# A Mamba, mixture-of-experts and attention block on one core: expert weights and normalisations moved to ScalarE, combining by summed transposes

## Chip, cores and metric

The kernel runs on one core of one Trainium2 chip. The metric is the time of one execution in device microseconds (us). TensorE (PE in the rows, PEld for its weight loads), VectorE (DVE), ScalarE (ACT), GpSimd (POOL) and SyncE (SP, which issues the DMAs) each run their own instruction queue in order and wait for each other through semaphores.

## The reference, cut

```python
x = x + ssm(ctx, z=layernorm(x))          # per batch: conv, silu, softplus, a 16-state scan, gate
x = x + moe(layernorm(x))                 # per token: router, top 2 of 8 experts, project, RMS norm
x = x + layernorm(x) @ attention.T        # attention = softmax(q k^T) of the context
x = x + lowrank(layernorm(x))             # 8 weighted low-rank products
...
def moe(x):
    logits = x @ router_w + router_b
    topk_vals, topk_idx = top_k(logits, 2); topk_w = softmax(topk_vals)
    full_w = sum(one_hot(topk_idx, 8) * topk_w[..., None], axis=-2)
    h = einsum('td,edf->etf', x, expert_w) + expert_b
    combined = einsum('etf,te->tf', silu(h), full_w)
    y = x + combined @ proj_w + proj_b
    return norm_w * (y / sqrt(mean(y * y) + 1e-6))
def scan(delta, u, B, C):                 # state (256 channels x 16) over 256 steps
    state = state * exp(delta * A) + (delta * u) * B
    y = sum(state * C)
```

There are 4 batches of 256 tokens, width 256, and 8 experts of 256x256. All is float32.

## The kernel before

The work has two kinds of piece. A **batch** piece (b = 0 to 3) is one step of the state-space part for 256 tokens. A **unit** piece (j = 0 to 7) is one step of everything behind it for 128 tokens; units 2b and 2b+1 belong to batch b.

A batch goes: convolution on TensorE (`xc`), silu (`uth`, `uhalf` on ScalarE, `u` on VectorE), the small products `dtBC` and `dt`, softplus (`sp_abs`, `sp_pos`, `sp_exp`, `sp_log` on ScalarE, `delta` on VectorE), the normalised x `zn` transposed to the gate (`zT`, `zth`, `gate`), and then for each of the 16 states n: `dA` = exp on ScalarE into PSUM, `dBu` on GpSimd, the `scan` on VectorE, the product with C (`g`, into the tile hC) on VectorE, and `gT`, four transposes on TensorE that accumulate in PSUM. The tiles dA, dBu and hC have two buffers each: step n+2 of ScalarE waits for `g` of step n, and step n+2 of GpSimd for `scan` of step n. The rows of B and C are written to DRAM (`BC_rows`) and read back to all partitions in four parts per batch (`BC`).

A unit goes: `xn1` (first LayerNorm), transposed and split in a high and a low float32r part (`xh`, `xl`), `logit`, the top two and their weights (`top`, `gap`, `gexp`, `gden` to `whalf`, a 128x8 tile), and four chunks c of two experts each: `expert` on TensorE into one of two PSUM banks hE, tanh on ScalarE (`silu`), (tanh + 1) * h on VectorE (`eg`). The sum over the experts is `combT`: TensorE multiplies each 128x128 piece of `eg` with a diagonal matrix of that expert's weights. GpSimd makes these eight diagonals (`wdiag`). Then come `proj`, `yv`, the RMS norm (`yss`, `yve`, `yrms`, `ynw`), `x2`, the second LayerNorm (`a_stats`, `a_mv`, `a_ve`, `a_rstd`, `xn2`), `xn2T`, the attention product `xm`, `x3`, the third LayerNorm (`xn3`), `h1`, `lg2`, `vx`, `avx`, `avxT`, `o` and `xout`.

Nothing chooses an order at run time. The table `WHEN` gives each piece its place in its engine's instruction order, one number per batch or unit, and `run` writes the pieces out in that order. In the rows a tile has the name of its buffer: eth, eg, wdiag, avx and avxT are parts of ew_raw, pP, pA, pB, hE, yT and dA are PSUM banks, x is x1, x2 or x3, xn is xn1, xn2 or xn3, and h is h1. L908 is the helper `mm` of nearly all matmuls.

## Time and profile before

| | |
|---|---|
| median of 3 runs | 283.02 us (281.72 to 285.43) |
| the profiled execution | 280.89 us, span 279.1 us |
| mean granted TensorE clock | 0.933 |
| busy: TensorE | 238.9 us, 86% of the span |
| busy: VectorE | 223.0 us, 80% |
| busy: GpSimd | 152.5 us, 55% |
| busy: ScalarE | 149.4 us, 54% |

The span is the time from the first to the last instruction; 1.8 us of the execution lie outside it. The busy shares are means over a program whose parts have different limits, so the stretches have to be read one by one. A granted clock of 1.00 is 2.4 GHz, and 0.50 is 1.2 GHz.

### The profile page before, as it was taken

To read this page: it belongs to the slowest core of one execution; us is meant where nothing else is said; L and a number is where in the kernel's file an instruction comes from. 1 tells how busy PE (TensorE), PEld (TensorE's weight loads), DVE (VectorE), ACT (ScalarE), POOL (GpSimd) and SP (SyncE) were. 2 spreads that over 40 slices of the span, in tenths; PEclk is the share of its full clock that TensorE was granted. 3 is DMA by queue.
4 is the path that set the end of the run, shared out by engine and by line. 5 is a ranking of instruction groups with operands and counts; after the bars stand their busy time and mean duration, and the time that the engine had idled before them with its cause. 6 is when DMAs were issued, how large, how long until landed. Compare 5 with 4: busy or idle time off the path is not lost.

```text
span 279.1 us, 4324 instructions
## 1 busy us (share of the span) xinstructions
PE 238.9 (86%) x1324; PEld 193.7 (69%) x1324; DVE 223.0 (80%) x472; ACT 149.4 (54%) x414; POOL 152.5 (55%) x183
## 2 busy tenths in 40 slices
...
GB/s 263 369 124 382 94 119 354 137 0 113 39 255 353 2 4 0 0 67 312 230 0 2 1 152 19 20 0 4 0 19 4 1 0 21 0 0 21 19 0 39
DMA packets 7526, 24.70 MB, mean 89 GB/s; under 512 B 1224, under 2 KB 2896, under 8 KB 7120
## 3 DMA queue, kind: packets, MB, share of 16 engines
...
## 4 chain that ended last, share of the span: by engine, by line
PE 33%; DVE 13%; issue 4%; ACT 2%; POOL 0%; POOLq 0%; DVEq 0%; ACTq 0%
PE hE L908 10%; PE pB L908 6%; DVE dA L783 5%; PE pA L908 5%; PE pP L908 5%; PE dA L908 4%; PE yT L989 2%; DVE hC L796 2%; DVE ew_raw L713 1%; PE pB L996 1%; DVE ew_raw L890 1%; PE dA L996 1%; PE pA L996 1%; DVE gap L828 0%; ACT L559 0%
## 5 line engine op out<-in xcount | busy, mean ns | idle before, releaser
L458 POOL TENSOR_TENSOR dBu<-du,Brep 128x512 f32<-128x512 f32 x64 | 84.2, 1323 | 31.2 <-DVE dA L783 29.3
L783 DVE TENSOR_TENSOR_SCAN dA<-dA,dBu 128x512 f32<-128x512 f32 x64 | 77.4, 1219 | 2.8 <-ACT dA L599 2.6
L599 ACT ACTIVATE dA<-delta,negA_n 128x256 f32<-128x256 f32 (+1 forms) x128 | 55.1, 463 | 0.0
L989 PE MATMUL yT<-early_sb,hC 128*128 128x128 f32 x256 | 41.7, 301 | 5.5 <-DVE hC L796 5.2
L796 DVE TENSOR_TENSOR hC<-dA,Crep 128x512 f32<-128x512 f32 x64 | 42.8, 680 | 1.8 <-PE yT L989 1.4
L989 PEld LDWEIGHTS yT<-early_sb,hC 128*128 128x128 f32 x256 | 33.4, 155 | 13.5 <-DVE hC L796 9.9
L597 ACT ACTIVATE dA<-zero 128x1 f32<-128x1 f32 x64 | 10.9, 170 | 38.0 <-DVE hC L796 38.0
L908 PE MATMUL hE<-ew_hi,xh 128*128 128x512 f32 x64 | 27.4, 428 | 0.6 <-DVE logit L822 0.5
L607 ACT ACTIVATE ew_raw<-hE 128x512 f32<-128x512 f32 x32 | 19.0, 592 | 15.5 <-PE hE L908 15.5
L713 DVE SCALAR_TENSOR_TENSOR ew_raw<-ew_raw,hE 128x512 f32<-128x512 f32 x32 | 21.5, 677 | 5.7 <-ACT ew_raw L607 5.6
L908 PE MATMUL hE<-ew_lo,xh 128*128 128x512 f32 x64 | 25.3, 395 | 0.0
L908 PE MATMUL hE<-ew_hi,xl 128*128 128x512 f32 x64 | 25.2, 394 | 0.0
L908 PE MATMUL pA<-ew_raw 128*128 128x128 f32 x192 | 23.8, 275 | 0.0
L908 PEld LDWEIGHTS pA<-ew_raw 128*128 128x128 f32 x192 | 22.8, 192 | 0.2
L908 PE MATMUL pP<-ctx,early_sb 128*128 128x256 f32 x64 | 17.5, 434 | 5.4 <-DVE gate L755 3.8
L908 PEld LDWEIGHTS pP<-ctx,early_sb 128*128 128x128 f32 x64 | 13.9, 224 | 8.5 <-DVE gate L755 4.2
L500 POOL TENSOR_TENSOR ew_raw<-early_sb,whalf 128x1024 f32<-128x1024 f32 x8 | 15.3, 1907 | 0.2
L908 PEld LDWEIGHTS hE<-ew_hi,xh 128*128 128x128 f32 x64 | 12.1, 189 | 4.1 <-DVE ew_raw L713 1.7
L434 POOL TENSOR_TENSOR brstd<-bve,neg_half 128x1 f32<-128x1 f32 x8 | 4.5, 557 | 18.4 <-DVE bve L705 18.4
L908 PEld LDWEIGHTS hE<-ew_lo,xh 128*128 128x128 f32 x64 | 12.0, 188 | 2.9
L908 PEld LDWEIGHTS hE<-ew_hi,xl 128*128 128x128 f32 x64 | 12.1, 189 | 1.8
L908 PE MATMUL hE<-eb_rows,ones2r 128*128 128x512 f32 x32 | 12.6, 395 | 0.0
...
## 6 DMA issues: line engine op xcount, KB each, us to landing
...
late_sb<-late SPq DMA_DIRECT2D x1, 1950.0 KB, 10.2
...
```

What stands on the lines that cost most here:

```text
L434: nc.gpsimd.tensor_tensor(dst, src, neg_half[:, 0:src.shape[-1]], ALU.pow).then_inc(done.sem, 1)
L458: nc.gpsimd.tensor_tensor(dBu[:, n % 2], du[:, b % 2], rows(Brep, b, n).unsqueeze(1).to_broadcast([P, H, L]), ALU.mult).then_inc(dBu_done. ...
L500: nc.gpsimd.tensor_tensor(wdiag[:, :, :], ident.unsqueeze(1).to_broadcast([P, E, P]), whalf[:, j % 2, :].unsqueeze(2).to_broadcast([P, E, ...
L597: fn(dA[n % 2][:, L:L + 1], zero[:, :], ACT.Copy)
L599: i = fn(halves(dA[n % 2][:, :])[:, h, h:], delta[:, b % 2, h, h:], ACT.Exp, scale=negA_n[:, h * DS + n:h * DS + n + 1])
L607: fn(eth[:, c], hE[(c + 1) % 2][:, :], ACT.Tanh, scale=0.5).then_inc(eth_done.sem, 1)
L713: v.scalar_tensor_tensor(eg[:, c], eth[:, c], 1.0, hE[(c + 1) % 2][:, :], ALU.add, ALU.mult).then_inc(eg_done.sem, 1)
L783: v.tensor_tensor_scan(out=dA[n % 2][:, :], data0=dA[n % 2][:, :], data1=dBu[:, n % 2].rearrange("p h l -> p (h l)"), initial=0.0, op0=ALU ...
L796: v.tensor_tensor(hC[:, n % 2], halves(dA[n % 2][:, :]), rows(Crep, b, n).unsqueeze(1).to_broadcast([P, H, L]), ALU.mult).then_inc(g_done. ...
L908: return nc.tensor.matmul(out_, lhsT, rhs, start=first, stop=last, **kw)
L989: i = nc.tensor.matmul(halves(yT[:, :])[:, k, h * P:(h + 1) * P], hC[:, n % 2, h, k * P:(k + 1) * P], ident, is_transpose=True, start=Fals ...
L996: last = nc.tensor.transpose(dst[:, h * P:(h + 1) * P], src[:, h * P:(h + 1) * P], ident)
```

## The change

1. **Expert weights.** ScalarE adds two 128x256 ACTIVATEs to each of the 32 chunks (4 chunks of 8 units). They turn tanh into w * tanh + w with the token's weight as scale and bias, so `silu` of a unit now waits for `whalf`. `eg` is then a plain product.
2. **Sums on GpSimd.** `wdiag` is gone. `esum` adds chunks 0, 1 and 2 with two 128x512 additions per unit.
3. **Combining.** `combT` is no longer 16 matmuls with diagonals but 8 transposes that accumulate in PSUM: four of esum, four of the last chunk.
4. **Normalisations.** `zn`, `xn1` and `xn3` move from VectorE to ScalarE as rstd * x + shift; GpSimd makes each shift (-mean * rstd) after each rstd.
5. **Second LayerNorm folded.** `xn2` is gone. TensorE transposes x2 itself; GpSimd makes x2c = x2 + shift, and x3 = product * rstd + x2c. The rows of the attention sum to one, so this gives the same x3.
6. **norm_w.** GpSimd makes ynw = y * norm_w, and `x2` becomes ynw * yrms + x1.
7. **Order.** All tables of WHEN are new, and the semaphores of the B and C parts are kept for even and odd batches apart. On the DMA queue `late` (the second half of the constants) moves behind the second batch's `BC_rows`.

```diff
-        "BC": ((2, 8, 14, 19), (4, 9, 15, 20), (6, 11, 16, 21), (7, 13, 18, 23)), "late": ((3,),),
+        "BC": ((2, 8, 14, 19), (3, 9, 15, 20), (4, 10, 16, 21), (6, 11, 17, 24)), "late": ((7,),),
...
+            def shift(dst, mean, rstd):
+                return nc.gpsimd.tensor_scalar(dst, mean, rstd, -1.0, ALU.mult, ALU.mult)
...
-                    wait(pool, wdiag_done, j - 2)
+                    wait(pool, eth_done, j - 2)
                     nc.gpsimd.tensor_tensor(whalf[:, j % 2, :], pick0[:, :], pick1[:, :], ALU.add).then_inc(whalf_done.sem, 1)
-                if (j := at("wdiag")) is not None:
-
-                    if j == 0:
-                        pool.wait_ge(experts_split, PIECES)
-                    wait(pool, whalf_done, j)
-                    wait(pool, combT_mm, j - 1)
-                    nc.gpsimd.tensor_tensor(wdiag[:, :, :], ident.unsqueeze(1).to_broadcast([P, E, P]),
-                                            whalf[:, j % 2, :].unsqueeze(2).to_broadcast([P, E, P]), ALU.mult).then_inc(wdiag_done.sem, 1)
+                for c in range(1, CHUNKS - 1):
+                    if (j := at("esum", c - 1)) is None:
+                        continue
+                    wait(pool, eg_done, j, c + 1)
+                    if c == 1:
+                        wait(pool, combT_mm, j - 1)
+                        nc.gpsimd.tensor_tensor(esum, eg[:, 0], eg[:, 1], ALU.add).then_inc(esum_done.sem, 1)
+                    else:
+                        wait(pool, esum_done, j, c - 1)
+                        nc.gpsimd.tensor_tensor(esum, esum, eg[:, c], ALU.add).then_inc(esum_done.sem, 1)
+                if (j := at("ynw")) is not None:
+                    wait(pool, yv_done, j)
+                    wait(pool, x2_done, j - 1)
+                    nc.gpsimd.tensor_tensor(ynw[:, :], xn1b[:, j % 2], cst["norm_w"], ALU.mult).then_inc(ynw_done.sem, 1)
...
                     rsqrt(arstd[:, :], ave[:, :], a_ve, j, None, a_rstd)
+                    wait(pool, a_rstd, j)
+                    shift(ashift[:, :], amv[:, 0:1], arstd[:, :]).then_inc(a_shift.sem, 1)
+                    wait(pool, a_shift, j)
+                    nc.gpsimd.tensor_scalar(x2c[:, :], x2[:, :], 1.0, ashift[:, :], ALU.mult, ALU.add).then_inc(x2c_done.sem, 1)
...
                     fn(eth[:, c], hE[(c + 1) % 2][:, :], ACT.Tanh, scale=0.5).then_inc(eth_done.sem, 1)
+                    wait(act, eth_done, j, 2 * c + 1)
+                    wait(act, whalf_done, j)
+                    for k in range(2):
+                        w = whalf[:, j % 2, 2 * c + k:2 * c + k + 1]
+                        i = fn(eth[:, c, k * D:(k + 1) * D], eth[:, c, k * D:(k + 1) * D], ACT.Identity, scale=w, bias=w)
+                    i.then_inc(eth_done.sem, 1)
...
+                if (b := at("zn")) is not None:
+                    if b == 0:
+                        act.wait_ge(x_in, 16)
+                    wait(act, g_shift, b)
+                    wait(act, zT_done, b - 1)
+                    for h in range(H):
+                        i = fn(zn[:, h], xin[:, b, h], ACT.Identity, scale=grstd[:, h:h + 1], bias=gshift[:, h:h + 1])
+                    i.then_inc(zn_done.sem, 1)
...
             def weighted_silu(j, c):
-                wait(dve, eth_done, j, c + 1)
-                v.scalar_tensor_tensor(eg[:, c], eth[:, c], 1.0, hE[(c + 1) % 2][:, :], ALU.add, ALU.mult).then_inc(eg_done.sem, 1)
+                wait(dve, eth_done, j, 2 * c + 2)
+                v.tensor_tensor(eg[:, c], hE[(c + 1) % 2][:, :], eth[:, c], ALU.mult).then_inc(eg_done.sem, 1)
...
-                    v.tensor_tensor(x2[:, :], ynw[:, :], x1_of(j), ALU.add).then_inc(x2_done.sem, 1)
+                    v.scalar_tensor_tensor(x2[:, :], ynw[:, :], yrms[:, :], x1_of(j), ALU.mult, ALU.add).then_inc(x2_done.sem, 1)
...
-                    v.tensor_tensor(x3[:, j % 2], bank_a(j)[:, D:], x2[:, :], ALU.add).then_inc(x3_done.sem, 1)
+                    wait(dve, x2c_done, j)
+                    v.scalar_tensor_tensor(x3[:, j % 2], bank_a(j)[:, D:], arstd[:, :], x2c[:, :], ALU.mult, ALU.add).then_inc(x3_done.sem, 1)
...
-                    wait(pe, eg_done, j, c + 1)
                     for k in range(2):
                         for h in range(H):
-                            i = mm(bank_a(j)[:, h * P:(h + 1) * P], eg[:, c, k * D + h * P:k * D + (h + 1) * P], wdiag[:, 2 * c + k],
-                                   c == 0 and k == 0 and h == 0, c == CHUNKS - 1 and k == 1 and h == H - 1, skip_group_check=True)
+                            i = nc.tensor.matmul(bank_a(j)[:, h * P:(h + 1) * P], part[:, k * D + h * P:k * D + (h + 1) * P], ident, is_transpose=True,
+                                                 start=c == k == h == 0, stop=c == k == h == 1, skip_group_check=True)
```

What the new tables do to the instruction order is shown at three places. The first is ScalarE in the scan of batch 2, at the first expert chunks of unit 2; ew_raw<-hE is the tanh, ew_raw<-ew_raw,whalf the two new ACTIVATEs, dA the exponentials of one scan step. Before:

```order
L607 ACTIVATE ew_raw<-hE 128x512
L563 ACTIVATE uth<-pP 128x512
L597 ACTIVATE dA<-zero 128x1
L599 ACTIVATE dA<-delta,negA_n 128x256
L599 ACTIVATE dA<-delta,negA_n 128x255
L617 ACTIVATE gexp<-gap 128x1
L607 ACTIVATE ew_raw<-hE 128x512
L597 ACTIVATE dA<-zero 128x1
```

And after:

```order
L683 ACTIVATE xn2T<-pA 128x256
L633 ACTIVATE ew_raw<-hE 128x512
L638 ACTIVATE ew_raw<-ew_raw,whalf 128x256 x2
L622 ACTIVATE dA<-zero 128x1
L624 ACTIVATE dA<-delta,negA_n 128x256
L624 ACTIVATE dA<-delta,negA_n 128x255
L633 ACTIVATE ew_raw<-hE 128x512
L638 ACTIVATE ew_raw<-ew_raw,whalf 128x256 x2
L622 ACTIVATE dA<-zero 128x1
```

Between two scan steps ScalarE now has three ACTIVATEs per chunk where it had one, and gexp of the unit, which stood behind its second tanh, now stands ahead of its first (a few rows above the piece shown).

The second is TensorE at the combining of unit 1, in the scan of batch 2; pA<-ew_raw and pA<-early_sb,ew_raw are combT, yT<-early_sb,hC is gT. Before:

```order
L908 MATMUL pP<-u,early_sb 40x256 x2
L989 MATMUL yT<-early_sb,hC 128x128 x8
L908 MATMUL pA<-ew_raw 128x128 x16
L996 MATMUL hE<-early_sb,xn 128x128 x2
L908 MATMUL pP<-dtBC,dtp 128x256 x2
```

And after:

```order
L1018 MATMUL yT<-early_sb,hC 128x128 x4
L1076 MATMUL pA<-early_sb,ew_raw 128x128 x4
L1018 MATMUL yT<-early_sb,hC 128x128 x4
L1025 MATMUL hE<-early_sb,xn 128x128 x2
L1076 MATMUL pA<-early_sb,ew_raw 128x128 x4
L943 MATMUL pP<-early_sb,zn 128x128 x4
L937 MATMUL pA<-late_sb,combT 128x256 x2
```

The 16 matmuls in one block became two blocks of four transposes, with a scan step's transposes between them.

The third is the DMA queue in the first batch. Before:

```order
L401 DMA xin<-x 128x2048
L389 DMA BC_rows<-dtBC 32x256
L399 DMA Brep<-BC_rows 128x1024
L399 DMA Crep<-BC_rows 128x1024
L403 DMA late_sb<-late 128x3900
L404 DMA eb_raw<-expert_b 128x16
```

And after:

```order
L392 DMA BC_rows<-dtBC 32x256
L402 DMA Brep<-BC_rows 128x1024
L402 DMA Crep<-BC_rows 128x1024
L406 DMA late_sb<-late 128x3900
L407 DMA eb_raw<-expert_b 128x16
```

The two lists look alike, but the BC_rows at the head of the second is that of batch 1, where in the first it is that of batch 0: the constants in late_sb now wait for the second batch's dtBC.

## Rows read from the trace of the kernel before

**Rows 1.** By stretch: us, busy us (instructions) of PE, PEld, DVE, ACT, POOL; clock, DMA.

```profile
24.00:60.00 36.00, 22.43 (x88) 16.81 (x88) 31.82 (x44) 22.99 (x64) 22.17 (x17) 0.73 0.46 180
60.00:120.00 60.00, 49.32 (x273) 39.86 (x274) 58.45 (x107) 38.87 (x106) 43.69 (x47) 0.93 0.27 89
120.00:212.00 92.00, 90.50 (x565) 76.85 (x564) 87.62 (x186) 58.50 (x171) 64.23 (x76) 0.99 0.20 63
212.00:279.10 67.10, 61.91 (x353) 49.60 (x351) 33.88 (x111) 19.10 (x56) 17.81 (x31) 1.00 0.03 11
```

**Rows 2.** Chain that ended last, 198 to 208 us: start, us, engine, tile, line.

```profile
198.81 2.68 PE pA L908 x24
...
207.09 0.44 PE yT L989 x4
```

**Rows 3.** Groups by line, VectorE: busy us, mean ns of one, idle before.

```profile
L730 DVE TENSOR_SCALAR zn<-xin,gmv,grstd 128x256 f32<-128x256 f32 x8 | 5.4, 719 | 0.3 <-POOL grstd L434 0.3
...
L743 DVE SCALAR_TENSOR_TENSOR u<-uth,uhalf 128x512 f32<-128x512 f32 x4 | 3.8, 951 | 7.1 <-ACT uhalf L534 7.1
L848 DVE SCALAR_TENSOR_TENSOR ynw<-xn1b,yrms,late_sb 128x256 f32<-128x256 f32 x8 | 3.8, 474 | 0.2 <-POOL yrms L434 0.2
...
L709 DVE TENSOR_SCALAR xn<-x,mmv,mrstd 128x256 f32<-128x256 f32 x8 | 3.2, 399 | 1.5 <-POOL mrstd L434 1.4
```

**Rows 4.** In order of time, VectorE and GpSimd, 113 to 118 us.

```profile
113.78 3.24 DVE L730 TENSOR_SCALAR zn<-xin,gmv,grstd 128x256 f32<-128x256 f32 x2
...
114.92 1.96 POOL L500 TENSOR_TENSOR ew_raw<-early_sb,whalf 128x1024 f32<-128x1024 f32 x1
...
116.94 1.75 DVE L743 SCALAR_TENSOR_TENSOR u<-uth,uhalf 128x512 f32<-128x512 f32 x1
```

**Rows 5.** Groups by line, ScalarE.

```profile
L607 ACT ACTIVATE ew_raw<-hE 128x512 f32<-128x512 f32 x32 | 19.0, 592 | 15.5 <-PE hE L908 15.5
...
L597 ACT ACTIVATE dA<-zero 128x1 f32<-128x1 f32 x64 | 10.9, 170 | 38.0 <-DVE hC L796 38.0
...
L580 ACT ACTIVATE aexp<-aexp,arec 128x256 f32<-128x256 f32 x8 | 3.6, 503 | 0.3 <-DVE arec L776 0.3
```

**Rows 6.** Groups by line, GpSimd.

```profile
L458 POOL TENSOR_TENSOR dBu<-du,Brep 128x512 f32<-128x512 f32 x64 | 84.2, 1323 | 31.2 <-DVE dA L783 29.3 <-DMA Brep<-BC_rows 1.4
...
L477 POOL TENSOR_TENSOR xn1b<-xn,late_sb 128x256 f32<-128x256 f32 x8 | 5.1, 640 | 1.5 <-DVE xn L709 1.5
...
L482 POOL TENSOR_SCALAR gden<-gexp 128x1 f32<-128x1 f32 x8 | 2.0, 252 | 4.4 <-ACT gexp L617 4.4
```

**Rows 7.** In order of time, the first batch, 17 to 27 us.

```profile
17.48 0.84 ACT L545 ACTIVATE sp_abs<-pP,early_sb 128x256 f32<-128x256 f32 x2 [1.82 <-PE pP L908]
...
18.57 0.74 POOL L434 TENSOR_TENSOR grstd<-gve,neg_half 128x2 f32<-128x2 f32 x1 [15.51 <-DVE gve L725]
...
26.75 1.22 DVE L783 TENSOR_TENSOR_SCAN dA<-dA,dBu 128x512 f32<-128x512 f32 x1
```

**Rows 8.** DMA issue (KB, us to landing); then in order of time, 37 to 49.

```profile
late_sb<-late SPq DMA_DIRECT2D x1, 1950.0 KB, 10.2
...
37.48 0.32 SPq L389 DMA_DIRECT2D BC_rows<-dtBC  x1
...
41.92 4.11 POOL L458 TENSOR_TENSOR dBu<-du,Brep 128x512 f32<-128x512 f32 x3 [1.36 <-DMA Brep<-BC_rows]
...
46.59 2.04 PE L908 MATMUL pP<-ctx,late_sb 128*128 128x256 f32 x4 [2.75 <-DVE gate L755]
```

**Rows 9.** In order of time, the last unit, 259 to 264 us.

```profile
259.38 0.42 DVE L852 TENSOR_TENSOR x<-ynw,x 128x256 f32<-128x256 f32 x1
...
264.10 0.42 DVE L867 TENSOR_TENSOR x<-pP,x 128x256 f32<-128x256 f32 x1 [1.34 <-PE pP L908]
```

**Rows 10.** The view of rows 1 for two shorter stretches.

```profile
40.00:50.00 10.00, 6.22 (x24) 5.33 (x24) 8.47 (x13) 7.33 (x18) 6.14 (x5) 0.51 0.91 348
140.00:160.00 20.00, 19.85 (x123) 16.58 (x122) 19.89 (x36) 16.55 (x44) 15.32 (x16) 1.00 0.00 1
```

More of the change, by code:

```diff
@@ L298, in build @@
         brstd = sb("brstd", [P, 1])
-        xn2 = sb("xn2", [P, D])
+        bshift = sb("bshift", [P, 1])
+        x2c = sb("x2c", [P, D])
         xn2T = sb("xn2T", [P, H, P])
```

172 lines of the change are left out of this document (87 added, 85 removed), and 55 rows, old and new, of the table WHEN.

## The prediction

> **What bounds the kernel now.** The first view is busy time by stretch [rows 1]. From 24 to 60 us no engine is full, but VectorE is nearest (31.8 of 36 us): one batch alone runs there, a ring of ScalarE, VectorE and GpSimd. From 60 to 120 VectorE is full (58.5 of 60). From 120 to 212, where the last scans end, TensorE (90.5 of 92) and VectorE (87.6) are both nearly full. From 212 to the end TensorE alone is (61.9 of 67.1; the 5.2 us of idle lie in the last unit). ScalarE and GpSimd are never full: 58.5 and 64.2 of 92 us. The second view, the chain that ended last, says the same of the tail: behind 198 us it is TensorE work nearly without a break, and 2.68 us of it in one piece are 24 combining matmul records [rows 2]. So work taken from TensorE pays from 120 us on, work taken from VectorE before 212, and between the two only the smaller saving counts.
>
> **Combining (TensorE).** A float32 matmul is two records, so the 16 matmuls of a unit are 32; 24 take 2.68 us, which makes 3.57 us a unit. A transpose is one record, and four take 0.44 us [rows 2], so the eight new ones cost 0.88. Each unit saves 2.7 us of TensorE, 21.5 in all: 4 units in 120 to 212 (10.8), 3 behind it (8.1), one ahead of 120, where VectorE sets the pace.
>
> **Normalisations (VectorE).** xn1, xn2, xn3 cost 0.40 each (one group of them stands for the three), ynw 0.47. x2 becomes an instruction of ynw's form, 0.47 for 0.42, and so does x3 [rows 3, 9]; eg keeps its size. The eight instructions of zn take 5.4 us, of which one pair has 3.24 us, so the other three pairs take 0.72 each. That is 1.67 - 0.11 = 1.56 us a unit and 0.72 a batch. The long pair and the u behind it, 1.75 us where the other three u take 0.69 (3.8 us for four), ran while GpSimd ran wdiag [rows 3, 4]: 3.6 us lost, and both wdiag and zn leave. Ahead of 120: two xn1, one ynw, one xn2, three zn and the 3.6, together 7.4 us. From 120 to 212: four xn1 (1.6), three to four each of ynw, xn2 and xn3 (about 5), less 0.5: 6.2 us.
>
> **ScalarE.** A chunk gets two ACTIVATEs of 128x256 with pointer operands. The nearest row is the attention scaling, 0.50 us each, 0.45 in a row (3.6 us for 8) [rows 5]: 0.91 a chunk, 29 us in all, on top of a 0.59 us tanh. zn, xn1 and xn3 add about 11. ScalarE goes from 149 to about 190 us. From 120 to 212 it had 58.5 and gets 14 chunks (12.7) and 7 normalisations (3.2): 74.4 us. This is not on the path as long as the exponentials of the scan are in time: they waited 38 us for VectorE in all [rows 5], which is the cover. If it goes, each chunk costs VectorE a wait.
>
> **GpSimd.** It loses wdiag (1.9 us, 15.3 in all) and gains two sums a unit (a dBu took 1.32), ynw (xn1b took 0.64), x2c (one input: between the 0.25 of a tiny instruction and 0.64; I take 0.5, as it is as long as xn1b), and three shifts of 0.25, as gden [rows 4, 6]. That is 4.5 for 1.9 us a unit, so from 152 to about 175 us. It had 44 us of slack in 60 to 120 and 120 to 212 together [rows 1] and waited 29 us for the scans; I cost it at nothing. esum of chunks 0 to 2 is hidden behind the last chunk's matmuls and eg.
>
> **Order at the start.** sp_abs began at 17.48; now zn of batch 0 stands ahead of it on ScalarE and waits for grstd (ends 19.31) and two shifts, so sp_abs begins near 20.5, less what g_stats gains by its earlier place. Behind it are softplus, du and the first scan (26.75) [rows 7]. The scans of the first batch stand apart with waits between them (31.8 of 36 us), which takes up part of it: +1 us. On the DMA queue late_sb goes behind BC_rows of batch 1, issued at 37.48; with 10.2 us to landing it is there near 48.5, and the q product, which started at 46.59, needs it. Behind q on TensorE stand the scan's transposes, and VectorE's products wait for those: +1 us. In return the B part that held GpSimd for 1.36 us comes early [rows 8], which delayed no scan. Bounds for the start: 0 (the ring catches up) to +4 (both in full).
>
> **The last units.** x2 to x3 took 4.7 us [rows 9]. x2 is now transposed at once, and the chain of statistics, arstd, shift and x2c runs beside it; that gives back about 1 us of latency a unit. xn1 and xn3 cost one more hop, and the first tanh of a unit holds ScalarE until whalf is there: about as much the other way.
>
> **The sum**, against the profiled execution (280.9 us, of which 279.1 are the span). Start: +2. To 120 us: 7.4 us off VectorE, but in the first 60 us the ring is as much ScalarE's, so about half: -4. From 120 to 212: TensorE would need 90.5 - 10.8 = 79.7 us, and the new order also moves about 2.5 us of its work behind the scans; VectorE needs 87.6 - 6.2 + 1 (two pieces pulled ahead) = 82.4. VectorE is then the fuller one; at the share of 95% that it has now, 82.4 / 0.95 = 86.7 for 92: -5.3. The tail: 61.9 - 8.1 + 2.5 = 56.3 us of TensorE and 5.2 of idle for 67.1: -5.6, of which I give back 1 for longer hops: -4.6. Together -11.9: 269.0. The profiled run lies 2.1 us under the median of the three shown and 0.8 under their lowest; I carry half of that over: **270 us**.
>
> **A rule against it.** In this trace the granted clock stood at 0.93 and 0.99 in 60 to 212 us, with the scan's transposes among its matmuls, and at 0.51 from 40 to 50 us, where TensorE was busy for 6.2 of 10 us [rows 1, 10]. The Trainium skill ("TensorE: Matmul & The Clock Gate", Part 4: PE-mode transpose) says that transposes do not count as work that raises TensorE's clock in the way matmuls do. By that rule a change that turns 256 matmul records into 64 transposes could lower the clock; by the rows the clock holds. What it would cost is the fourth rival.
>
> **Rivals.** (1) *Both engines give all:* 257. Start 0, all of 7.4, then TensorE's limit, 79.7 - 2.5 = 77 us, at its share of 98%: 78.6 for 92, and the tail -5.6, less 2 for a scan end that comes too early to be used: 280.9 - 7.4 - 13.4 - 3.6 = 256.5. For it: both full engines are relieved at once. Against it: VectorE's 82.4 us don't fit in 78.6.
> (2) *ScalarE becomes a bound:* 275. In its fullest 20 us it did 83% (16.55 us) [rows 10]. 74.4 us at 83% are 89.6 for 92: -2.4; -2 ahead of 120, -3.5 in the tail, +2: 275. For it: its queue is in order, and it waits for other engines between most instructions.
> (3) *The scan ring waits behind the silu, slower:* A step's dA comes behind 0.59 + 0.91 us of one chunk. The ring has two buffers: scan 1.22 [rows 7], product about as u 0.69, ScalarE about 1.0 (0.17 and two exponentials of the size above) make 2.9 us, against 3.8 us of VectorE work for two steps, so 0.9 us is free. If each of the 22 chunks ahead of the scans' end costs VectorE 0.9 us (two chunks stand a step apart, as the order of unit 2 shows) and each of 5.5 units 1 us more for whalf behind a dBu on GpSimd, that is +25.3, against which stands VectorE's saved work ahead of 212, 7.4 + 6.2: 280.9 + 2 + 25.3 - 13.6 - 4.6 = 290. It turns slower than before from about 0.7 us a chunk. Against it: VectorE has other work than scans to fill a gap.
> (4) *The clock falls:* If 60 to 212 had the 0.73 of 24 to 60 us, TensorE's 124 us there would take 165, 13 over the 152 that there are, and the tail 56.3 / 0.73 + 5 = 82 for 67: 280.9 + 2 + 13 + 15 = 311. The rows speak against it: TensorE stays above 80% busy.
>
> **How the numbers follow.** Forecast 269 to 270: 0.50, its own range 264 to 275. Rival 1: 0.15. Rival 2: 0.22. Rival 3: 0.09. Rival 4: 0.04. The range leaves out rivals 3 and 4 and a little at each end: low 257 (start 0, both engines give all), high 281 (start +4, -1 to 120 us, -2 to 212, -2 in the tail). Two per cent, about what a measurement of this kernel can tell, puts the bounds at 277.4 and 288.7. Faster: nearly all of the forecast, rival 1 and two thirds of rival 2, 0.80. Same: the rest of rival 2, a rim of the forecast and a milder rival 3, 0.13. Slower: 0.07.
>
> **What would show it.** TensorE's busy time falls to near 217 us, VectorE's to near 205, ScalarE's rises to about 190, GpSimd's to about 175. The new ACTIVATEs take 0.5 us. The scans end near 203 us instead of 212. The first scan starts 1 to 3 us later, and the q product near 48 us. The forecast is wrong if VectorE waits for dA or eth for more than some 8 us in all (rivals 2 and 3), if the new sums on GpSimd stretch VectorE's instructions as wdiag did, if the clock in 60 to 212 us is under 0.9, or if GpSimd, in order, makes VectorE wait for dBu.

## The result, and the profile of the changed kernel

| | before | changed kernel |
|---|---|---|
| median of 4 runs | 283.21 us (281.72 to 285.43) | 266.39 us (266.06 to 266.81) |
| ratio, 95% interval | | 0.940 (0.934 to 0.947) |
| profiled execution, span | 280.89, 279.1 us | 266.69, 264.9 us |
| busy: TensorE, VectorE | 238.9, 223.0 us | 224.3, 208.6 us |
| busy: ScalarE, GpSimd | 149.4, 152.5 us | 191.6, 173.8 us |

The change makes the kernel 6.0% faster. The forecast was 270 us, with 257 to 281 as its range.

First the view by stretch of the changed kernel (columns as in [rows 1]; the last two rows answer to [rows 10]):

```profile
24.00:60.00 36.00, 21.84 (x84) 15.72 (x84) 32.53 (x42) 25.85 (x65) 23.25 (x20) 0.74 0.69 263
60.00:120.00 60.00, 52.03 (x251) 40.66 (x252) 56.61 (x101) 50.99 (x136) 46.41 (x55) 0.86 0.22 72
120.00:212.00 92.00, 87.53 (x515) 72.02 (x516) 87.12 (x193) 80.86 (x220) 77.91 (x109) 1.00 0.15 51
212.00:264.90 52.90, 47.54 (x236) 35.48 (x235) 22.76 (x72) 27.14 (x69) 20.40 (x41) 0.99 0.04 13
...
40.00:50.00 10.00, 5.23 (x27) 3.79 (x25) 8.93 (x11) 9.72 (x23) 7.48 (x8) 0.79 0.99 343
...
140.00:160.00 20.00, 17.92 (x102) 15.07 (x103) 19.89 (x40) 18.68 (x51) 18.06 (x25) 1.00 0.02 7
```

The same clock times now cut other work, since the program runs ahead of before. A cut at a fixed instruction is better: VectorE's gated y, which ends the scans of a batch (line 803 before, 840 now). It starts in batches 0 to 3 at

| | y(0) | y(1) | y(2) | y(3) | end of span |
|---|---|---|---|---|---|
| before | 66.68 | 111.07 | 159.02 | 213.35 | 279.1 |
| changed | 68.30 | 111.56 | 157.86 | 202.81 | 264.9 |

So y(0) is 1.6 us later; from y(0) to y(1) 1.1 us are gained, from y(1) to y(3) **11.0 us** (102.3 to 91.2), and behind y(3) 3.7 us (65.8 to 62.1). The stretch from y(1) to y(3), called the middle below, read by the same view, of before and of the changed kernel:

```profile
111.07:213.35 102.28, 98.10 (x606) 82.36 (x604) 97.51 (x197) 62.98 (x184) 70.96 (x86) 0.98 0.18 57
```

```profile
111.56:202.81 91.25, 87.01 (x503) 70.67 (x501) 89.86 (x186) 84.37 (x228) 79.52 (x107) 1.00 0.14 50
```

Before, TensorE (96%) and VectorE (95%) led and the two others stood at 62% and 69%. Now VectorE is busy for 98.5% of the middle, TensorE for 95%, ScalarE for 92% and GpSimd for 87%: all four are nearly full. The chain that ended last, 198 to 208 us, answers to [rows 2] (start, us, engine, tile, line):

```profile
198.30 1.62 PE hE L937 x7
199.92 1.73 PE pB L937 x8
201.65 0.25 PE pA L1025 x2
201.90 0.88 PE yT L1018 x8
...
203.26 1.64 PE hE L937 x7
...
204.92 0.61 ACT ew_raw L633
```

The 2.68 us piece of 24 combining records is gone, and the chain now passes through ScalarE too. Groups by line of VectorE, ScalarE and GpSimd, for [rows 3, 5, 6]:

```profile
L885 DVE SCALAR_TENSOR_TENSOR x<-ynw,yrms,x 128x256 f32<-128x256 f32 x8 | 3.8, 475 | 0.1
...
L783 DVE SCALAR_TENSOR_TENSOR u<-uth,uhalf 128x512 f32<-128x512 f32 x4 | 3.8, 946 | 1.2 <-ACT uhalf L559 1.2
```

```profile
L638 ACT ACTIVATE ew_raw<-ew_raw,whalf 128x256 f32<-128x256 f32 x64 | 35.0, 593 | 6.2 <-POOL whalf L506 5.3
L633 ACT ACTIVATE ew_raw<-hE 128x512 f32<-128x512 f32 x32 | 18.6, 583 | 2.3 <-PE hE L937 2.3
L622 ACT ACTIVATE dA<-zero 128x1 f32<-128x1 f32 x64 | 10.5, 164 | 12.7 <-DVE hC L833 11.5 <-DVE delta L788 0.8
```

```profile
L468 POOL TENSOR_TENSOR dBu<-du,Brep 128x512 f32<-128x512 f32 x64 | 82.4, 1297 | 16.5 <-DVE dA L820 16.2
L513 POOL TENSOR_TENSOR ew_raw<-ew_raw 128x512 f32<-128x512 f32 x8 | 10.7, 1340 | 5.2 <-DVE ew_raw L758 5.2
...
L520 POOL TENSOR_TENSOR ynw<-xn1b,late_sb 128x256 f32<-128x256 f32 x8 | 5.1, 642 | 0.0
...
L530 POOL TENSOR_SCALAR x2c<-x,ashift 128x256 f32<-128x256 f32 x8 | 3.9, 483 | 0.8
```

The exponentials' wait for VectorE, the slack of ScalarE, shrank from 38.0 to 11.5 us, and GpSimd's wait for the scans from 29.3 to 16.2. The new ACTIVATEs cost 0.59 us each, not 0.50. Of VectorE's own waits (engine, line and releaser: us in total, times, longest) the two longest groups are these. All of the first, for the weighted tanh, lies behind y(3); the second is one wait at the start; in the middle only 0.3 us are recorded.

```profile
DVE ew_raw L758 <- ACT ew_raw L638: 10.2, 6, 3.5
...
DVE ew_hi L799 <- DMA ew_raw<-experts: 5.9, 1, 5.9
```

### The profile page after: what moved, and what is told of

The parts are those of the page before. It is cut to its first block, busy times and chain, and to the rows that moved or that the text cites. A ratio compares the mean times of both kernels' runs of the same rounds, so it can differ in the third digit from the quotient of the medians.

```text
span 264.9 us, 4112 instructions
## 1 busy us (share of the span) xinstructions
PE 224.3 (85%) x1132; PEld 175.0 (66%) x1132; DVE 208.6 (79%) x432; ACT 191.6 (72%) x502; POOL 173.8 (66%) x239
## 4 chain that ended last, share of the span: by engine, by line
ACT 26%; DVE 25%; PE 21%; issue 15%; POOL 8%; DMA 3%; DVEq 0%; POOLq 0%; ACTq 0%; SPq 0%
DVE dA L820 8%; ACT dA L624 7%; PE pP L937 5%; DVE hC L833 5%; PE hE L937 5%; ACT ew_raw L638 3%; PE dA L937 3%; DMA ctx<-ctxT 3%; PE pB L937 2%; ACT ew_raw L633 2%; ACT L584 2%; PE yT L1018 2%; POOL dBu L468 1%; PE pB L1025 1%; DVE ew_raw L758 1%
## 5 line engine op out<-in xcount | busy, mean ns | idle before, releaser
L468 POOL TENSOR_TENSOR dBu<-du,Brep 128x512 f32<-128x512 f32 x64 | 82.4, 1297 | 16.5 <-DVE dA L820 16.2
L1018 PE MATMUL yT<-early_sb,hC 128*128 128x128 f32 x256 | 43.3, 302 | 12.6 <-DVE hC L833 12.5
L1018 PEld LDWEIGHTS yT<-early_sb,hC 128*128 128x128 f32 x256 | 33.0, 154 | 22.9 <-DVE hC L833 17.2
L638 ACT ACTIVATE ew_raw<-ew_raw,whalf 128x256 f32<-128x256 f32 x64 | 35.0, 593 | 6.2 <-POOL whalf L506 5.3
L758 DVE TENSOR_TENSOR ew_raw<-hE,ew_raw 128x512 f32<-128x512 f32 x32 | 21.9, 684 | 10.6 <-ACT ew_raw L638 10.2
L937 PE MATMUL hE<-ew_hi,xh 128*128 128x512 f32 x64 | 28.0, 437 | 1.3 <-DVE ew_raw L758 1.0
L937 PE MATMUL hE<-ew_hi,xl 128*128 128x512 f32 x64 | 25.6, 400 | 0.0
L937 PE MATMUL pP<-ctx,early_sb 128*128 128x256 f32 x64 | 19.7, 475 | 3.7 <-DMA ctx<-ctxT 2.3
L937 PEld LDWEIGHTS pP<-ctx,early_sb 128*128 128x128 f32 x64 | 15.4, 247 | 7.5 <-DMA ctx<-ctxT 2.7
L622 ACT ACTIVATE dA<-zero 128x1 f32<-128x1 f32 x64 | 10.5, 164 | 12.7 <-DVE hC L833 11.5
L437 POOL TENSOR_TENSOR grstd<-gve,neg_half 128x2 f32<-128x2 f32 x4 | 3.1, 786 | 16.9 <-DVE gve L770 16.9
L513 POOL TENSOR_TENSOR ew_raw<-ew_raw 128x512 f32<-128x512 f32 x8 | 10.7, 1340 | 5.2 <-DVE ew_raw L758 5.2
L937 PEld LDWEIGHTS hE<-ew_hi,xl 128*128 128x128 f32 x64 | 12.4, 193 | 1.8
L937 PE MATMUL pB<-late_sb,ew_raw 128*128 128x256 f32 x48 | 11.6, 385 | 0.0
## 6 DMA issues: line engine op xcount, KB each, us to landing
ew_raw<-experts SPq DMA_DIRECT2D x1, 2048.0 KB, 10.5
```

What stands on the lines that cost most here:

```text
L468: nc.gpsimd.tensor_tensor(dBu[:, n % 2], du[:, b % 2], rows(Brep, b, n).unsqueeze(1).to_broadcast([P, H, L]), ALU.mult).then_inc(dBu_done. ...
L513: nc.gpsimd.tensor_tensor(esum, eg[:, 0], eg[:, 1], ALU.add).then_inc(esum_done.sem, 1)
L622: fn(dA[n % 2][:, L:L + 1], zero[:, :], ACT.Copy)
L638: i = fn(eth[:, c, k * D:(k + 1) * D], eth[:, c, k * D:(k + 1) * D], ACT.Identity, scale=w, bias=w)
L758: v.tensor_tensor(eg[:, c], hE[(c + 1) % 2][:, :], eth[:, c], ALU.mult).then_inc(eg_done.sem, 1)
L937: return nc.tensor.matmul(out_, lhsT, rhs, start=first, stop=last, **kw)
```

## The experiments

Each kernel is the changed one with one edit. Times are medians of 4 runs (10 for e1_matmuls and e2_norms_vector). Ratios are against the kernel before. There were three occasions: e0, e1, e2 and e7; then e4, e6, e9 and e10, on another chip; then e11 to e14. The medians of the kernel before were 281.6, 281.8 and 283.2 us on them, so a difference of a microsecond between medians of two occasions says nothing. The spans and the starts of y come from one profiled execution each. The middle repeats well: 91.19 to 91.32 us in four kernels that do the same work there (changed, e0, e6, e11). The stretch from y(0) to y(1) does not: 41.5 to 44.1 us in the same four.

| run | median us | ratio, 95% interval | span | y(0) to y(1) | middle | behind y(3) |
|---|---|---|---|---|---|---|
| e0_same | 264.78 | 0.939 (0.927 to 0.951) | 264.1 | 43.0 | 91.2 | 62.0 |
| e1_matmuls | 284.72 | 1.010 (1.006 to 1.014) | 283.0 | 45.1 | 100.4 | 70.1 |
| e2_norms_vector | 283.15 | 1.008 (1.004 to 1.012) | 281.2 | 45.9 | 101.7 | 66.1 |
| e7_no_sums | 269.34 | 0.957 (0.948 to 0.966) | 266.0 | 41.5 | 92.1 | 64.5 |
| e4_weigh_last | 286.43 | 1.015 (1.010 to 1.020) | 285.9 | 45.5 | 102.8 | 71.5 |
| e6_late_early | 265.93 | 0.942 (0.935 to 0.949) | 264.4 | 44.1 | 91.3 | 62.1 |
| e9_two_products | 265.06 | 0.935 (0.928 to 0.942) | 263.9 | 44.4 | 91.4 | 61.3 |
| e10_half_g | 265.00 | 0.942 (0.937 to 0.948) | 261.2 | 41.3 | 90.9 | 62.2 |
| e12_half_weights | 263.98 | 0.933 (0.926 to 0.939) | 262.2 | 43.0 | 90.7 | 60.5 |
| e13_both_less | 259.92 | 0.920 (0.913 to 0.926) | 256.8 | 40.3 | 89.6 | 60.5 |
| e11_start | 264.59 | 0.937 (0.930 to 0.944) | 262.7 | 41.5 | 91.2 | 62.1 |
| e14_product_vector | 269.04 | 0.950 (0.943 to 0.956) | 267.8 | 44.6 | 92.9 | 63.2 |

### The changed kernel again

> The changed kernel itself, unchanged, as the yardstick for the runs beside it. Every theory: 266.4 us, within 0.5.

264.78 us, span 264.1, 1.6 us under what was expected. This is the base of the differences below.

### Combining by matmuls again

The weights stay on ScalarE and the sums on GpSimd; only TensorE's part goes back to 16 matmuls a unit.

```diff
-  4 transposes of esum, 4 of eg[:, 3], accumulating
+  for m in ((0, 1, 2), (3,))[c]:   # chunks behind each of the two waits
+      for k in range(2):
+          for h in range(H):
+              i = mm(bank_a(j)[:, h * P:(h + 1) * P], eg[:, m, k * D + h * P:...], ident, ...)
```

> The changed kernel with TensorE's saving alone undone: the combining is again 16 float32 matmuls a unit (with the identity as the second operand, over the four weighted chunks), while GpSimd still makes its sums and everything still waits for them. TensorE gets 2.7 us a unit back, 21.5 in all. Theory A (TensorE's relief gave the gain of the last batch and of the tail, 9.5 and 3.6 us of the 14.2): most of it goes, 278 to 281 us. Rival B (VectorE's relief gave what was won up to the end of the scans): only the tail gets longer, some 6 us, 272.

284.72 us, above every number expected: the gain is gone whole. TensorE's busy time rises by 19.0 us (225.8 to 244.8) and the span by 18.9. The middle:

```profile
112.55:212.90 100.35, 97.32 (x599) 81.68 (x597) 90.25 (x187) 84.67 (x228) 79.40 (x107) 1.00 0.15 46
```

VectorE's work is as it was (90.25); TensorE's went from 87.0 to 97.3 at the same clock of 1.00, and the stretch follows it (+9.2) at 97% busy, close to the 96% of the kernel before. Of the 10.3 us that TensorE has more here, 9.2 count: all but its small margin in the changed kernel.

### xn1, xn3 and the norm_w product back on VectorE

```diff
-  act: xn1 = Identity(x1, scale=mrstd, bias=mshift); xn3 likewise
+  dve: v.tensor_scalar(xn1, x1, mmv[:, 0:1], mrstd, ALU.subtract, ALU.mult); xn3 likewise
-  pool: ynw = xn1b * norm_w;  dve: x2 = ynw * yrms + x1
+  dve: ynw = xn1b * yrms * norm_w;  dve: x2 = ynw + x1
```

> The changed kernel with most of VectorE's saving undone: xn1 and xn3 back on VectorE in their old form (they leave ScalarE), the norm_w product back on VectorE (it leaves GpSimd). VectorE gets about 9.7 us more, ScalarE 9.5 us less, GpSimd 5 us less; the shifts are still made. Theory A (TensorE's relief gave most): +2 to +3, 269. Rival B (VectorE sets the pace up to the end of the scans): two thirds of the 9.7 lie there, 273. Rival C (ScalarE, now 72% busy, has become the bound): faster, 262.

283.15 us, 18 above the base and far above the expected numbers. VectorE's busy time grew by 9.8 us (209.5 to 219.3), the span by 17.1. The middle:

```profile
113.50:215.15 101.65, 90.40 (x504) 71.88 (x502) 95.69 (x198) 81.59 (x219) 77.59 (x103) 0.98 0.14 45
```

The middle is 10.5 us longer: 5.9 us of it are VectorE's added work, 4.6 are gaps that it didn't have (5.96 idle against 1.4). VectorE's waits in the middle by releaser show where they come from. First the base, where there is one line only, then this kernel:

```profile
DVE hC L833 <- issue: 0.3, 1, 0.3
```

```profile
DVE dA L807 <- ACT dA L620: 2.5, 2, 1.8
DVE hC L820 <- PE yT L1017: 0.9, 1, 0.9
DVE xn L842 <- POOL mrstd L437: 0.9, 1, 0.9
DVE dA L807 <- POOL dBu L468: 0.6, 1, 0.6
```

VectorE stands in its queue for mrstd of GpSimd, and ScalarE stands in its own for what VectorE makes later (3.6 us for hC there), and then VectorE waits for the exponentials. Where xn1 and xn3 stand in VectorE's order here was chosen by hand, once; another order might lose less. The granted clock differs too: 0.83 for 0.92 between y(0) and y(1), which took 2.9 us longer, and 0.98 for 1.00 in the middle, where TensorE did the same work in 90.4 us for 87.0. How much is the waits' and how much the clock's is not separated. So the 17 us are an upper price of the work that was put back.

### The norm_w product alone back on VectorE

The last two lines of the diff above.

> The changed kernel with the norm_w product alone back on VectorE (5.4 us more on VectorE, 2.7 of them between y(1) and y(3); 5.1 less on GpSimd), without the two normalisations whose return cost 17 us together with it. Theory V (each microsecond of VectorE counts once): the stretch becomes 94, the whole 268 to 271. Theory W (most of the 17 us came from VectorE waiting in order for mrstd and brstd of GpSimd, and for what follows from that): 265.5 to 267.5 here.

269.04 us. The span grows by 3.7 us for 3.8 us more VectorE work (209.5 to 213.3), and the middle by 1.7 for 1.8 (89.8 to 91.6 busy). In the middle that is **one for one**: an engine that is 98.5% busy sets the pace. That the whole span agrees as well is luck: 1.6 us of its 3.7 lie between y(0) and y(1), where VectorE's work is unchanged (40.3 us in both) and the granted clock was 0.85 for 0.92, and behind y(3) 2.0 us more work cost 1.2. Compared with this kernel, e2_norms_vector is 13.4 us of span longer for 6.0 us of VectorE work, so the extra waits come with xn1 and xn3.

### No sums on GpSimd, 16 transposes

```diff
-  esum = eg[0] + eg[1] + eg[2] on GpSimd; transposes of esum and eg[3]
+  transposes of eg[0], eg[1], eg[2], eg[3], all accumulating in PSUM
```

> The changed kernel without GpSimd's sums: the combining is 16 transposes a unit, four of each chunk, that accumulate in PSUM. TensorE gets 0.88 us a unit more (7.0 in all), GpSimd 2.6 us a unit less (20.9). Theory A (TensorE bound in the last batch and the tail): about 4 us slower, 270 to 271. Rival D (the sums cost waits: TensorE for the sums, GpSimd's queue, VectorE beside GpSimd): 264 to 266.

269.34 us. GpSimd's busy time falls by 19.5 us (to 153.8), TensorE's rises by 3.4 (to 229.2). Relief of GpSimd brings nothing that outweighs this: the middle grows by 0.9, the time behind y(3) by 2.5, which is what TensorE is given there (56.5 to 59.0 busy). It is not a test of GpSimd alone, since TensorE's added work stands against the relief.

### The weight last

```diff
-  act: eth = w * tanh + w (two ACTIVATEs, scale and bias); dve: eg = h * eth
+  dve: eg = (tanh + 1) * h
+  act: eg = w * eg (two ACTIVATEs, scale alone), in slots of its own behind it
```

> The changed kernel with the weight applied last: ScalarE only evaluates the tanh, VectorE makes eg = (tanh + 1) * h in one pass straight from the bank, and ScalarE then scales eg by the weight in place (scale pointer only). 64 ACTIVATEs of 0.59 us become 64 of 0.50 (-5.8 us on ScalarE), the tanh no longer waits for the router's weights, and the expert banks come free earlier. The changed kernel took 264.8 us on this chip, with the gated y of batches 1 and 3 91.2 us apart, in which VectorE was busy 89.8, TensorE 87.0 and ScalarE 84.4. Theory V (VectorE sets the middle, TensorE the tail): those 91.2 stay within 0.5, the tail gains up to 3 us where VectorE waits 10.2 us for the weighted tanh: 262 to 265. Theory S (ScalarE shares the bound in the middle): 2 to 3 us more there: 258 to 261. If the weighting queues behind other work on ScalarE, the sums and transposes start later: 267 or more.

286.43 us, 21.7 above the base, although ScalarE is busy for 5.6 us less and no engine has more instructions. This was meant as a better version, and both theories with a gain were wrong about it; the expectation's third case (the weighting queues, 267 or more) came, 19 us above its bound. Its waits (as above):

```profile
POOL ew_raw L514 <- ACT ew_raw L641: 20.0, 8, 5.1
...
ACT ew_raw L641 <- DVE ew_raw L764: 15.7, 10, 2.9
ACT dA L623 <- DVE hC L839: 13.8, 16, 3.0
POOL gden L496 <- ACT gexp L669: 12.9, 6, 5.5
...
PEld pA L1082 <- POOL ew_raw L517: 11.8, 5, 3.1
```

A chunk now goes TensorE, ScalarE, VectorE, ScalarE, GpSimd, TensorE. ScalarE's queue stands for 15.7 us until VectorE has made eg. GpSimd stands behind that for 20 us with its first sums (5.2 in the base). TensorE stands behind GpSimd with the transposes (10.3 us, in the base 1.8). Every one of these is an in-order queue with the scan's work behind the waiting instruction. The order of the changed kernel, with both ScalarE steps next to each other, has one crossing less. The middle and the stretch behind y(3):

```profile
111.66:214.42 102.76, 92.09 (x504) 74.73 (x502) 90.30 (x187) 79.93 (x226) 78.39 (x106) 0.95 0.13 45
...
214.42:285.90 71.48, 60.99 (x291) 47.15 (x291) 28.37 (x93) 31.05 (x84) 27.34 (x51) 0.93 0.04 12
```

VectorE has its old 90.3 us of work and now stands idle for 12.5 us in the middle, 7.0 of them for GpSimd (4.0 for dBu, 3.0 for x2c). That is how the stop reaches it. A second thing differs that the waits don't show: the granted clock is 0.95 and 0.93 in these stretches, 1.00 in the base, and TensorE is busy for 5.1 and 4.5 us more with the same instructions. So the 22 us are the price of this order with the clock that came with it; the two were not separated. The new step was put right behind the tanh of the next chunk; no other placing was tried.

### Relief of single engines

Three kernels leave work out on one engine, one on two.

```diff
-  for a, w in (xh, ew_hi), (xl, ew_hi), (xh, ew_lo)
+  for a, w in (xh, ew_hi), (xh, ew_lo)                       # e9_two_products: TensorE
-  hC[:, n % 2] = dA * C
+  hC[:, n % 2, 0:1] = dA[0:1] * C, for odd n of batches 1-3   # e10_half_g: VectorE
-  for k in range(2): weighting ACTIVATE
+  for k in range(1): weighting ACTIVATE                      # e12_half_weights: ScalarE
```

> The changed kernel without one of the three partial products of the expert layer (low half of the activations times high half of the weights is left out, so the output lacks that correction): 64 matmuls of 0.40 us, 25.6 us off TensorE (3.2 per unit), nothing else changed. Theory V (VectorE is the bound between y of batch 1 and y of batch 3, 89.8 busy of 91.2 us): that stretch shrinks by 0.5 us at most although TensorE's work in it falls by 13 us; the 62 us after it shrink by up to 8: 256 to 261 in all. Theory T (TensorE sets it, as VectorE's busy time contains stretched instructions): the stretch falls to 84 to 87 us and the whole to 248 to 253.

> The changed kernel with the products of the scan output and C on half of the columns for every other state of batches 1 to 3 (128x256 in place of 128x512; the other half keeps older values, so that part of the output is not computed): 24 instructions shorter by 0.34 us, 8.2 us off VectorE, 2.7 per batch, nothing else changed. Theory V (VectorE is the bound from y(1) to y(3)): the 91.2 us fall by 3 to 5, until TensorE's 87.0 stand in the way, and the time to y(1) by up to 2.5: 258 to 261 in all. Theory T (TensorE is): the 91.2 fall by less than 1.5, 263 to 265.

> The changed kernel with the weight applied to one of the two experts of a chunk only (32 of the 64 weighting ACTIVATEs of 0.59 us left out, so the second expert's part is wrong in the output): 19 us off ScalarE, 9.4 of them between y(1) and y(3), nothing off the other engines. The half_g run took VectorE to 86.8 us in a stretch that stayed at 90.9, so something beside it sets the same pace. Theory C (ScalarE, 84.4 us busy plus 5.6 us of its waits for GpSimd's weights and shifts, shares the bound with VectorE): alone this relief leaves the stretch at 90 to 91, since VectorE's 89.8 remain, and the whole at 262 to 265. Theory S (ScalarE alone set it): the stretch falls to 86 to 88, the whole to 255 to 259.

> Both reliefs in one kernel: half of the weighting ACTIVATEs left out (19 us off ScalarE) and the products with C on half of the columns for every other state of batches 1 to 3 (8.2 us off VectorE); neither part of the output is complete. Theory C (the two engines share the bound): together they give what neither gave alone, the stretch y(1) to y(3) falls from 91 to 87.5 to 88.5, where TensorE's 87.0 stand, and the whole to 255 to 259. If GpSimd's chain of products and sums (79.4 busy, its waits in series) is the other bound, nothing more than the half_g run: the stretch 90 to 91, the whole 261 to 265.

The middle of the four, in that order:

```profile
111.26:202.65 91.39, 82.47 (x469) 65.50 (x467) 89.82 (x187) 84.23 (x228) 79.23 (x107) 0.98 0.16 50
```

```profile
108.16:199.03 90.87, 87.06 (x502) 70.56 (x500) 86.75 (x186) 84.35 (x228) 79.20 (x107) 1.00 0.16 51
```

```profile
111.04:201.72 90.68, 86.73 (x504) 70.89 (x502) 89.48 (x187) 76.39 (x209) 79.51 (x107) 1.00 0.16 51
```

```profile
106.76:196.31 89.55, 86.70 (x505) 71.00 (x503) 85.41 (x187) 76.31 (x209) 79.18 (x107) 1.00 0.16 51
```

TensorE relieved by 4.5 us: nothing (91.4). The expectation had counted 13 us, 0.40 us a matmul from its group; busy time fell by 4.5 only. The main reason is that the records of matmuls in a row overlap: behind y(3), at a clock of 1.00 in both, 18 matmuls fewer are 3.2 us less, 0.18 each. In the middle the clock was 0.98 for 1.00 as well, which takes back some of the relief. The kernel as a whole (265.1 us) lies above both expectations. VectorE relieved by 3.1 us: 0.3, where theory V had 3 to 5; V is wrong as a statement about relief. ScalarE relieved by 8.0: 0.5. VectorE by 4.4 and ScalarE by 8.0 together: 1.6, more than the sum of the two but short of the 2.7 to 3.7 of theory C, and by now TensorE is at 97%. So no single one of these three bounds the middle any more; GpSimd alone was not relieved. Work added to VectorE, or to TensorE above its margin, lengthens it about one for one; work taken away shortens it by a tenth of that or less on one engine, and by 1.6 for 12.4 us on two. Ahead of y(1), where VectorE leads with a wide margin (40.3 us of 43.0, the next at 36), its relief may count for more: there e10_half_g took 1.7 us less with 1.8 us less work. That isn't shown, since e7_no_sums and e11_start took 41.5 us there too, with VectorE's work unchanged. The combined kernel at 259.9 us shows the size of what could be had: 4.9 us by the medians, for 6.8 us less on VectorE and 14.2 less on ScalarE. By the spans it is 7.3, of which 2.7 lie between y(0) and y(1), at a clock of 0.98 for 0.92.

Behind y(3) the same: 8.0 us more TensorE (64.5 for 56.5) cost 8.1, 3.2 us less (53.3) brought 0.8. There half of the weighting ACTIVATEs is worth most, 1.5 us, as VectorE waits for them (10.2 us in the base, 7.7 with half).

### The start

```diff
-  "zn": ((2, 13, 32, 76),)   "late": ((7,),)
+  "zn": ((5.5, 13, 32, 76),) "late": ((2.5,),)   # e11_start; e6_late_early has the second alone
```

> The changed kernel with the load of late_sb issued directly behind the first pair of row broadcasts of batch 0 and ahead of the rest. The prediction had put the later product q of batch 0 down to this load (it landed 11.0 us after its issue at 40.1, and q ran at 52.2). If the load held it: q near 46 to 48, and nothing else until 68 us changes, 264 to 265.5. If q is held by what is ahead of it on its engines (the gate at 51.1 to 51.8): q stays at 52 and the time too. Rival on the other side: the rest of batch 0's rows then come behind the 11 us load and the first scans wait, 266 to 269.

> The changed kernel with two edits of its start: the normalisation zn of batch 0 stands behind the last of the delta steps on ScalarE, so sp_abs no longer waits behind it (it waited for GpSimd's gshift until 19.96 us, and sp_abs came at 20.96 against 17.5 before), and late_sb is loaded directly behind the first pair of row broadcasts. By the chain of the start the first scan comes 1.0 to 2.5 us earlier than at 30.5 and the whole follows by that: 262.5 to 264.5. Rival: the gain is swallowed by 68 us, since the gate of batch 0 (which then waits for zn) or the row broadcasts set y(0): 264.5 to 266.5.

265.93 and 264.59 us, both inside the 263.5 to 267.3 us of the base's own runs. In the order of time, base and e6_late_early:

```profile
39.01 0.43 SPq L406 DMA_DIRECT2D late_sb<-late  x1
...
50.68 0.68 DVE L792 SCALAR_TENSOR_TENSOR gate<-uth,pP 128x512 f32<-128x512 f32 x1
...
51.73 1.91 PE L937 MATMUL pP<-ctx,late_sb 128*128 128x256 f32 x4
```

```profile
49.71 0.68 DVE L791 SCALAR_TENSOR_TENSOR gate<-uth,pP 128x512 f32<-128x512 f32 x1
...
50.76 1.91 PE L936 MATMUL pP<-ctx,late_sb 128*128 128x256 f32 x4
```

With late_sb issued at 18.67 us and there 10.0 us later, q still starts 1.05 us behind the start of the gate product, as in the base. So the load does not hold q; it follows the gate. In e11_start sp_abs no longer stands behind zn, and starts at 19.02 us instead of 19.89; but VectorE casts expert weights (ew_hi) ahead of the first scan, and that starts at 30.10 against 29.40. So the detour of zn costs nothing that a plain reordering gets back. Up to y(1) this kernel is 1.5 us ahead, all of it behind y(0), with the granted clock at 0.94 between y(0) and y(1) (see below). No version was found that does the whole computation and is measurably faster than the changed kernel. Unfolding the second LayerNorm alone was not tried.

## Why the prediction was right, and where it was not

**What bounds the kernel** held: both full engines had to be relieved. Putting back TensorE's part alone loses all of the gain (284.7 us). Putting back VectorE's part alone does so too (283.2 us), but there the order and the clock have a share. By the one-for-one of e14_product_vector its 9.8 us of work would alone give about 275 us, which is an estimate (264.8 + 9.8).

**TensorE** was priced at 2.7 us a unit: the return to matmuls costs 19.0 us of busy time for 21.5 priced. But its busy time was to come to 217 us and came to 224.3, 14.6 less than before. A large part of the rest is missing ahead of y(1): TensorE runs 37 records fewer there and is busy for 80.8 us, where it had been for 80.2, with a lower granted clock (below). **VectorE** was to come to 205 and came to 208.6. The u of batch 2 that was stretched [rows 4] takes 0.68 us now; but in the start the u of batch 1 takes 1.75 us, where it had taken 0.69, beside a dBu of GpSimd (in order of time):

```profile
33.70 1.62 POOL L468 TENSOR_TENSOR dBu<-du,Brep 128x512 f32<-128x512 f32 x1 [0.66 <-DVE dA L820]
34.12 1.75 DVE L783 SCALAR_TENSOR_TENSOR u<-uth,uhalf 128x512 f32<-128x512 f32 x1
```

So the stretching isn't wdiag's alone, and it moved. The routing's gap went from 318 to 466 ns (8 of them) and the ew_hi casts from 419 to 553 ns (8); the ew_lo splits fell from 814 to 681 ns (8). These means hide single instructions: one cast took 1.49 us and three gaps 0.82 to 0.93, each beside a dBu, the others about what they had taken. The changes of these groups and the u add 2.2 us to what was forecast. The larger part is another thing. The times of all VectorE's groups, added up, fell from 249.4 to 232.2 us, 17.2 less, near the 18 forecast, while the busy time fell by 14.4. Successive records overlap (y(1) starts at 111.56 us and takes 0.67, and the next instruction starts at 112.15), so leaving out an instruction in a row saves less than its own time.

**ScalarE** is the term that was mis-sized: "0.50 us each, 0.45 in a row". The row taken had one pointer operand and the new instructions have two. They take 0.593 us, and a pair 1.09 for the 0.91 priced. In e4_weigh_last the same 64 ACTIVATEs with scale alone take 502 ns, so the second pointer is worth 91 ns. The Trainium skill ("ScalarE: Activation LUTs", What ACT_TABLE_LOAD costs) states 186 ns + 0.833 ns per element, and 93 ns more for each pointer operand. That estimates 585 and 492 ns for the two forms; the traces have 593 and 502. Total busy came out near the forecast all the same, 191.6 for about 190, and that is luck. The new ACTIVATEs and the three normalisations add 48.8 us by their groups for 40 priced (35.0 for 29, 13.8 for 11), but only 42.2 us of busy time, as records of different groups overlap, which the prediction had not counted.

**GpSimd**: esum 1.34 and 1.28 us, ynw 0.64, x2c 0.48, shifts 0.26 to 0.35; 173.8 us for about 175. That it costs nothing is borne out as far as it was tried: 19.5 us less there brought nothing that outweighed 3.4 us more on TensorE (e7_no_sums).

**The start, +2.** The first scan moved from 26.75 to 30.47 us, 3.7 for the 1 to 3 forecast, and y(0) by 1.6. The first half of the mechanism stands: zn waits on ScalarE for gshift, and sp_abs comes behind it.

```profile
19.96 1.09 ACT L648 ACTIVATE zn<-xin,gshift,grstd 128x256 f32<-128x256 f32 x2 [2.47 <-POOL gshift L440]
20.96 0.81 ACT L570 ACTIVATE sp_abs<-pP,early_sb 128x256 f32<-128x256 f32 x2
...
30.47 1.22 DVE L820 TENSOR_TENSOR_SCAN dA<-dA,dBu 128x512 f32<-128x512 f32 x1
```

The second half, "late_sb goes behind BC_rows of batch 1 ... and the q product needs it", failed: q came at 52.2 instead of near 48. The gate ahead of it starts at 51.12 us, where it had started at 45.77, and e6_late_early shows that the load does not hold q.

**To 120 us, -4.** With the start's +2 the kernel was to be 2 us ahead at 120 us. The third and the fifth scan of batch 2, which start at 118.61 and 125.66 before, start at 117.13 and 122.45 now: 1.5 and 3.2 us ahead, so the forecast for this point held. It came unevenly: at y(1), 111 us, nothing was won yet, with 1.1 us gained behind y(0) and 1.6 lost ahead of it. Between y(0) and y(1) the granted clock fell from 0.99 to 0.87. In windows of 5 us from 75, before and then changed:

```profile
75.00:80.00 5.00, 4.90 (x28) 3.45 (x26) 4.93 (x11) 3.73 (x11) 3.84 (x5) 1.00 0.53 123
80.00:85.00 5.00, 3.95 (x24) 3.06 (x24) 5.00 (x15) 3.19 (x11) 3.64 (x5) 1.00 0.98 321
85.00:90.00 5.00, 4.88 (x28) 3.98 (x27) 5.00 (x8) 3.96 (x11) 4.83 (x6) 1.00 0.98 399
```

```profile
75.00:80.00 5.00, 5.00 (x19) 3.06 (x19) 3.95 (x6) 3.37 (x11) 3.50 (x4) 0.66 0.17 59
80.00:85.00 5.00, 5.00 (x21) 4.57 (x20) 4.64 (x11) 4.13 (x9) 3.39 (x3) 0.50 0.99 258
85.00:90.00 5.00, 5.00 (x25) 4.19 (x24) 3.50 (x6) 4.41 (x11) 1.58 (x5) 0.82 0.79 319
```

With the clock at 1.2 GHz (80 to 85 us) or partly there, TensorE is full with 19 to 25 matmuls in 5 us, and VectorE, full before, idles 2.9 us in these 15. The kernels with the same work there are the changed one, e0, e6 and e11: 41.5 us at 0.94, 43.0 at 0.92, 44.1 at 0.88 and 43.3 at 0.87. The others fit roughly: 41.5 at 0.94 (e7_no_sums), 44.4 and 44.6 at 0.85 (e9_two_products, e14_product_vector), 45.5 and 45.9 at 0.83 (e4, e2), 45.1 at 0.87 with more on TensorE (e1); and with less work 40.3 at 0.98 (e13), 41.3 at 0.90 (e10), 43.0 at 0.87 (e12). That is rival 4 in small, in one place, at about 2 us by these numbers, which is an estimate. It is a correlation; no run set the clock, and why it fell here stays open.

**A rule against it.** The rule of the Trainium skill ("TensorE: Matmul & The Clock Gate", Part 4: PE-mode transpose), that transposes don't raise the clock as matmuls do, can now be held against three profiles: with matmuls for the transposes (e1_matmuls) the clock from y(0) to y(1) was 0.87, with transposes 0.92 (e0_same) and 0.87 (the changed kernel), and it was 1.00 in the middle of all three. The traces show no cost of this rule here; the kernel before had 0.99 and 0.98 in the same stretches.

**From 120 to 212, -5.3.** This is the largest miss, to the good side. The middle gained 11.0 us, but it begins at 111 and not at 120, and the stretched zn and u (3.6 us, at 113.8 and 116.9), which were booked ahead of 120, lie in it. From the third scan of batch 2 to y(3) 9.1 us were gained, from the fifth 7.3; so the miss is 2 to 4 us. The step that failed is "at the share of 95% that it has now": VectorE went to 98.5% of the middle, which is worth about 3 us (89.9 / 0.95 = 94.6 for 91.2). The share of a leading engine was taken as fixed. Its 4.8 us of idle time in the middle before were waits for ScalarE (2.3 us) and TensorE (1.4) for the most part; now 1.4 us are left. That relieving TensorE and reordering ScalarE took them away is likely, but no run shows which did it.

**The tail, -4.6.** 3.7 came. TensorE behind y(3) fell from 60.6 to 56.5, not by 8.1 less 2.5 but by 4.1, and its idle time stayed (5.2 before, 5.6 now). The 8.1 was right: the return to matmuls costs 8.0 there. The order had moved about 3.9 us of work there and not the 2.5 counted.

**The signs of being wrong.** One of them came: VectorE waited for dA and eth for 11.4 us (1.2 and 10.2), over the 8 named. The kernel before already had 8.2 (2.6 and 5.6), and the 10.2 lie behind y(3), where TensorE leads (91% busy), so they cost little: half of the weighting ACTIVATEs gives back 1.5 us there. None of the stretched instructions named above lies beside a sum, so the sums are not what wdiag was, but a dBu is; the clock was 0.86 from 60 to 120 us and 1.00 from 120 to 212, above 0.9 for both together; and no wait of VectorE for dBu is recorded.

**The sum** was 269.0 against 266.7 for the profiled execution, 2.3 too high: roughly the middle's miss, to the good, less 0.9 us in the tail. The total is this close partly because errors offset each other: TensorE's and VectorE's savings came out smaller than priced, and VectorE's share of the middle higher. Rival 1 (257) fell to VectorE's 89.9 us, as the prediction argued against it. Rival 2 (275) did not come, though ScalarE went beyond the 83% that it had taken as the limit, to 92% of the middle. Rival 3 stayed away (VectorE waited 1.2 us in all for dA); e4_weigh_last shows at 286 us what in-order waits of its kind can cost, clock included.
